# Cross-attention in 16 batches: W_out accumulated in PSUM on y, one batch later

## What was changed

y is no longer formed in the batch it belongs to. Batch b accumulates in one bank, per half, the products of WYX with X and of WY with G of batch b - 1 and then the three products of W_out with the attention output of batch b - 1 (out0, out1). For that X, the WY tensors and the split of G are kept longer, in more buffers. The mask of the attention part goes into the reciprocals (a new load, mrc, and a multiplication, mask_recips), so that VectorE forms R = mask * b_out + bank in one operation. The copy of y by ScalarE and the addition by GpSimd go. The groups of TensorE's list, of ScalarE's exponentials and evictions, and the place of PM and of the second half's output on VectorE change.

```diff
-PLACE = {0: ["bo", "V0", "M", "k0", "k1"], 1: ["A", "V1", "q0", "S"], 2: ["QA", "wo0", "q1", "wo1", "PM"], 3: ["y0", "y1"]}
-ORDER = [name for s in range(NQ) for name in PLACE[s]]
+PLACE = {0: ["bo", "V0", "M", "k0", "k1"], 1: ["A", "V1", "q0", "S"], 2: ["q1", "QA", "out0"], 3: ["PM", "out1"]}
+PLACE_LAST = {0: ["M"], 1: ["A", "out0", "S"], 2: ["QA", "out1", "PM"], 3: ["y0", "y1"]}
...
-        Gh, Gl = sb("Gh", [C, 2, T], F32R), sb("Gl", [C, 2, T], F32R)
-        X = sb("X", [C, T])
+        Gh, Gl = sb("Gh", [C, 3, T], F32R), sb("Gl", [C, 3, T], F32R)
+        X = sb("X", [C, 2, T])
...
-                past(sp, rden_done, at, 2, 0, j + 1)
+                past(sp, rc_masked, at, 2, 0, j + 1)
...
-            def tail(at, j):
-
-                evicted(pool, before(at), f"y{j}")
-                evicted(pool, at, f"wo{j}")
-                r = R[:, HALF * j:HALF * j + HALF]
-                nc.gpsimd.tensor_tensor(r, r, Y[:, nxt(at), HALF * j:HALF * j + HALF], ALU.add).then_inc(added, 1)
...
-                if name in ("y0", "y1"):
-                    j = int(name[1])
-                    past(act, added, at, 2, -2, j + 1)
-                    nc.scalar.copy(Y[:, at.par, HALF * j:HALF * j + HALF], src[:]).then_inc(out_sem(at, name), 1)
...
-                exps(at, 1, 1)
+                exps(at, 1, 1, 2, 3)
                 if more:
                     evict_v(at, 1)
-                exps(at, 1, 2, 3)
-                if more:
                     evict_q(at, 0)
                     narrow_q(at, 0)
                 layer0(at, "S")
                 raw(at, 0)
-                exps(at, 2, 0)
-                layer0(at, "QA")
-                exps(at, 2, 1)
+                exps(at, 2, 0, 1)
                 if more:
                     evict_q(at, 1)
+                layer0(at, "QA")
                 exps(at, 2, 2, 3)
                 if more:
                     narrow_q(at, 1)
-                exps(at, 3, 0, 1, 2)
-                if not is_last(at):
-                    layer0(at, "y0")
-                exps(at, 3, 3)
-                if not is_last(at):
-                    layer0(at, "y1")
+                exps(at, 3, 0, 1, 2, 3)
...
-                masked(at, R[:], j)
+                    past(dve, maskb_in, at, 16, 0, 0)
+                    if at.b() == 1:
+                        evicted(dve, At(0), "bo")
+                src = take(dve, at, f"out{j}")
+                cols = slice(HALF * j, HALF * j + HALF)
+                nc.vector.scalar_tensor_tensor(out=R[:, cols], in0=maskb[:, cols], scalar=bo[:], in1=src[:],
+                                               op0=ALU.mult, op1=ALU.add).then_inc(out_sem(at, f"out{j}"), 1)
...
+            def mask_recips(at, j):
+
+                past(dve, rden_done, at, 2, 0, j + 1)
+                past(dve, mrc_in, at, 16, 0, 16)
+                nc.vector.tensor_tensor(rc[:, j], rc[:, j], mrc[:, j], ALU.mult).then_inc(rc_masked, 1)
...
                 recips(at, 0)
+                mask_recips(at, 0)
                 layer0(at, "turn")
                 maxima(at, 3)
                 if back:
                     tail(at, 0)
+                if is_last(at):
                     tail(at, 1)
-                layer0(at, "PM")
...
...
                     high_od(at, 0)
                 if more:
                     maxima(following(at), 0)
+                    layer0(at, "PM")
+                    if back:
+                        tail(at, 1)
                 if more and has_front(following(at)):
                     high_g(following(at))
...
-            def product(dst, wh, wl, th, tl, stop=True):
-
-                pe.matmul(dst, wh, th, start=True, stop=False)
+            def product(dst, wh, wl, th, tl, start=True, stop=True):
+
+                pe.matmul(dst, wh, th, start=start, stop=False)
...
+            def layer0_out(dst, at, cols):
+
+                if at.b() == 0:
+                    pe.wait_ge(first_split, 2)
+                past(pe, g_split, at, 2, 0, 0)
+                past(pe, x_in, at, 16, 0, 16)
+                evicted(pe, at, "PM")
+                pe.matmul(dst, WYX[:, at.par], X[:, at.par, cols], start=True, stop=False)
+                past(pe, wy_split, at, 1, 0, 1)
+                n = turn_of(at)
+                product(dst, WYh[:, at.par], WYl[:, at.par], Gh[:, n, cols], Gl[:, n, cols], start=False, stop=False)
...
-                dst = put(pe, at, f"wo{j}")
+                dst = put(pe, at, f"out{j}")
+                layer0_out(dst[:], before(at), slice(HALF * j, HALF * j + HALF))
                 past(pe, od_split, at, 2, -1, j + 1)
-                product(dst[:], WOh[:], WOl[:], Odh[:, j], Odl[:, j]).then_inc(ready_sem(at, f"wo{j}"), 1)
+                product(dst[:], WOh[:], WOl[:], Odh[:, j], Odl[:, j], start=False).then_inc(ready_sem(at, f"out{j}"), 1)
```

More of the change, by code:

```diff
@@ L36 @@
 WARM = 6
-BACK = ["wo0", "wo1"]
+BACK = ["out0", "out1"]
 OUTS = {"V0": 2, "V1": 2}
@@ L42, with placed @@
 QT = HALF // 2
+def placed(b):
+    return PLACE_LAST if b == B - 1 else PLACE
 def names_of(b):
@@ L50, in names_of, with program @@
         return []
-    return [name for name in ORDER if name not in ELSEWHERE and not (b == 0 and name in BACK) and not (b == B - 1 and name in FRONT)
-            and not (b > 0 and name == "bo")]
-def program(nc, x, g, xT, gT, mask, mask_ck, w_first, w_second, w_third, wo, out):
+    order = [name for s in range(NQ) for name in placed(b)[s]]
+    return [name for name in order if name not in ELSEWHERE and not (b == 0 and name in BACK) and not (b > 0 and name == "bo")]
+def program(nc, x, g, xT, gT, mask, mask_ck, mask_rc, w_first, w_second, w_third, wo, out):
     with ExitStack() as ctx:
@@ L108, in program @@
         QAsb = Asb
-        WYG, WYX = sb("WYG", [C, C]), sb("WYX", [C, C])
-        WYh, WYl = sb("WYh", [C, C], F32R), sb("WYl", [C, C], F32R)
-        Y = sb("Y", [C, 2, T])
+        WYG, WYX = sb("WYG", [C, 2, C]), sb("WYX", [C, 2, C])
+        WYh, WYl = sb("WYh", [C, 2, C], F32R), sb("WYl", [C, 2, C], F32R)
         qs = sb("qs", [C, T])
@@ L125, in program @@
         PT = sb("PT", [C, 2, CQ, HP, CH])
-        rc = sb("rc", [C, 2, 2 * CH])
+        rc, mrc = sb("rc", [C, 2, 2 * CH]), sb("mrc", [C, 2, 2 * CH])
         rbs = sb("rbs", [C, 2, HALF])
@@ L178, in program @@
         normalised = sem("normalised")
-        rden_done = sem("rden_done")
-        last_mask_in, masked_first = sem("last_mask_in"), sem("masked_first")
+        rden_done, mrc_in, rc_masked = sem("rden_done"), sem("mrc_in"), sem("rc_masked")
+        last_mask_in = sem("last_mask_in")
         last_pv, last_raw, last_rb, last_norm = sem("last_pv"), sem("last_raw"), sem("last_rb"), sem("last_norm")
@@ L184, in program @@
         od_high, od_split = sem("od_high"), sem("od_split")
-        added = sem("added")
         stats_done, aggr_done, ve_done, rstd_done = sem("stats_done"), sem("aggr_done"), sem("ve_done"), sem("rstd_done")
@@ L247, in nxt, with turn_of @@
             return (at.par + 1) % 2
+        def turn_of(at, shift=0):
+            return at.b(shift) % 3
         def batches(body):
@@ L301, in split_g @@
             eng.wait_ge(g_high, 2 if at.b() < 0 else 1 if at.b() == 0 else at.b(2))
-            n, cols = nxt(at), slice(HALF * j, HALF * j + HALF)
-            eng.tensor_tensor(Gl[:, n, cols], G[:, n, cols], as32(Gh[:, n, cols]),
+            n, cols = turn_of(at, 1), slice(HALF * j, HALF * j + HALF)
+            eng.tensor_tensor(Gl[:, n, cols], G[:, nxt(at), cols], as32(Gh[:, n, cols]),
                               ALU.subtract).then_inc(first_split if at.b() < 0 else g_split, 1)
@@ L313, in load_x @@
             def load_x(b):
-                sp.dma_start(X[:], x[b]).then_inc(x_in, 16)
+                sp.dma_start(X[:, b % 2], x[b]).then_inc(x_in, 16)
             def load_turned(b):
@@ L325, in load_mask, with load_mask_rc @@
                 sp.dma_start(maskb[:], mask[b].to_broadcast([C, T])).then_inc(maskb_in, 16)
+            def load_mask_rc(b):
+                sp.dma_start(mrc[:], mask_rc[b].rearrange("p (j q) -> p j q", j=2)).then_inc(mrc_in, 16)
             def keep_recips(at, j):
-                past(sp, rden_done, at, 2, 0, j + 1)
+                past(sp, rc_masked, at, 2, 0, j + 1)
                 sp.dma_start(kept[C * j:C * j + C], rc[:, j]).then_inc(rc_kept[j], 16)
@@ L352, in _ @@
             sp.dma_start(second[:], w_second.rearrange("p (a c) -> p a c", c=C)).then_inc(l0_in, 16)
+            load_mask_rc(0)
             load_x(0)
@@ L370, in body @@
                     load_recips(before(at), 1)
+                    load_mask_rc(at.b())
                 if has_front(at):
@@ L400, in body @@
                         sp.dma_start(Qz[n][h::HR, h, :], qs[h::HR, :]).then_inc(q_spread[n], 16)
-                if back and not is_last(at):
-                    evicted(sp, at, "wo1")
-                    load_mask(at.b())
                 if at.b() == 1:
@@ L406, in body @@
```

(51 more changed lines are left out.)

## The program it belongs to

```python
def _L0(rgb, geo, ...):      # 8 heads of 16 channels, attention between channels
    res_p2r = xca(heads(rgb, wq_rgb), heads(geo, wk_point), heads(geo, wv_point)) @ proj_p2r.T
    res_r2p = xca(heads(geo, wq_point), heads(rgb, wk_rgb), heads(rgb, wv_rgb)) @ proj_r2p.T
    return transpose(rgb + res_p2r) + transpose(geo + res_r2p)     # y, [16, 128, 1024]

def _L1(x, q, k, v, masks, W_in, b_in, W_out, b_out):   # q = k = v = ctx; chunks of 64 tokens
    scores = jnp.einsum('bnqhd,bnkhd->bnhqk', qh, kh) * scale
    scores = scores + jnp.where(km[:, :, None, None, :] > 0, 0.0, NEG)
    attn = jax.nn.softmax(scores, axis=-1)
    out = jnp.einsum('bnhqk,bnkhd->bnqhd', attn, vh).reshape(N, T, C)
    out = out @ W_out.T + b_out
    out = out.transpose(0, 2, 1) * masks + x
    mu = jnp.mean(out, axis=2, keepdims=True)
    var = jnp.mean(jnp.square(out - mu), axis=2, keepdims=True)
    return (out - mu) * jax.lax.rsqrt(var + EPS)

x = _L0(x, ctx, ...)
return _L1(x, ctx, ctx, ctx, mask, ...)
```

## Where the time went without the edit

| | |
|---|---|
| median of 3 runs | 432.04 us (430.51 to 433.64) |
| profiled execution | 432.01 us, span 430.1 us |
| granted TensorE clock | 0.998 of full |
| TensorE / VectorE / ScalarE / GpSimd busy | 95% / 75% / 64% / 63% |
| GpSimd R + Y (L437), 30 times | 1277 ns each |
| VectorE R (L673) / reciprocal (L818) | 751 ns / 952 ns each |
| VectorE Gh cast (L841) | 1126 ns each (679 to 1552) |

### Its profile

The page is one execution under the profiler, slowest core; times in us unless marked ns, Lnnn a source line. Parts: engine busy times, 40 slices in busy tenths (PEclk is TensorE's granted clock), DMA queues, the critical chain, the costliest instruction groups (busy, mean ns, idle before and its releaser), DMA issues.

```text
span 430.1 us, 18552 instructions
## 1 busy us (share of the span) xinstructions
PE 407.9 (95%) x7857; PEld 310.2 (72%) x7857; DVE 323.5 (75%) x588; ACT 276.1 (64%) x644; POOL 272.8 (63%) x263
## 2 busy tenths in 40 slices
PE   8899999999999999999899999999999899999993
PEld 3677768777687777768677787777768677786752
DVE  8976567887688688777777677788767767786784
ACT  8795756758476685756667576685757567575440
POOL 5735565774576767477575665866567575667573
PEclk9999999999999999999999999999999999999999
DMA  7734546447554454745547565364845545553302
GB/s 218 292 106 131 195 156 226 159 133 253 174 205 169 158 203 141 253 137 174 196 121 242 176 189 188 107 232 157 253 156 174 206 142 192 180 197 130 133 32 100
DMA packets 29626, 75.12 MB, mean 175 GB/s; under 512 B 4392, under 2 KB 8872, under 8 KB 29544
## 3 DMA queue, kind: packets, MB, share of 16 engines
q1 hardware_dynamic: 29544, 73.93, 51.0%
HBM read 51.70 MB, written 10.42 MB: 144 GB/s over the span
## 4 chain that ended last, share of the span: by engine, by line
PE 81%; DVE 7%; ACT 6%; issue 4%; POOLq 0%; ACTq 0%; DVEq 0%; POOL 0%
PE sc L1070 15%; PE pv L1102 8%; PE dn L1118 7%; PE misc L987 7%; PE misc L937 6%; PE misc L947 6%; PE misc L978 6%; PE misc L938 5%; PE misc L939 4%; PE mx L1060 3%; PE sc L1084 3%; PE mx L1056 3%; ACT PT L591 3%; DVE R L673 3%; PE misc L953 2%
## 5 line engine op out<-in xcount | busy, mean ns | idle before, releaser
L429 POOL TENSOR_TENSOR mex<-nmx,i2b 128x512 bf16<-128x512 bf16 x127 | 133.9, 1075 | 103.3 <-DVE nmx L806 103.3
L591 ACT ACTIVATE PT<-sc,nb 128x256 f32<-128x256 f32 x256 | 109.2, 476 | 83.4 <-PE sc L1084 82.9
L806 DVE TENSOR_REDUCE nmx<-mx 128x8 bf16<-128x512 f32 x128 | 81.9, 682 | 17.2 <-PE mx L1060 16.5
L1070 PE MATMUL sc<-Qz,ks 64*64 64x128 f32 x2048 | 70.9, 275 | 0.5 <-ACT Qz L534 0.3
L1070 PEld LDWEIGHTS sc<-Qz,ks 64*64 64x64 f32 x2048 | 55.2, 132 | 14.1 <-issue 13.0
L442 POOL TENSOR_TENSOR Odl<-On,Odh 128x512 fp32r<-128x512 f32 x30 | 40.9, 1364 | 26.5 <-DVE Odh L831 26.5
L1102 PEld LDWEIGHTS pv<-PT,Vz 128*32 128x32 f32 x2048 | 32.4, 109 | 28.4 <-ACT PT L591 18.5
L1102 PE MATMUL pv<-PT,Vz 128*32 128x64 f32 x2048 | 45.6, 223 | 3.9 <-ACT PT L591 3.6
L303 POOL TENSOR_TENSOR Gl<-G,Gh 128x512 fp32r<-128x512 f32 x32 | 40.0, 1271 | 4.4 <-DVE Gh L841 4.4
L1118 PE MATMUL dn<-PT,third 128*32 128x128 f32 x1024 | 40.9, 274 | 2.0 <-DVE Kz L784 0.9
L437 POOL TENSOR_TENSOR R<-R,Y 128x512 f32<-128x512 f32 x30 | 38.3, 1277 | 4.6 <-DVE R L673 4.6
(11 more groups left out here) (138 smaller groups left out, 815.0 us busy)
## 6 DMA issues: line engine op xcount, KB each, us to landing
XT<-xT_in SPq DMA_DIRECT2D x16, 512.0 KB, 5.9
GT<-gT_in SPq DMA_DIRECT2D x16, 512.0 KB, 6.7
X<-x_in SPq DMA_DIRECT2D x16, 512.0 KB, 3.4
rbs<-kept SPq DMA_DIRECT2D x31, 256.0 KB
G<-g_in SPq DMA_DIRECT2D x15, 512.0 KB, 4.1
maskb<-mask_in SPq DMA_DIRECT2D x15, 512.0 KB, 4.7
Qz<-qs SPq DMA_DIRECT2D x60, 128.0 KB, 3.2
y_out<-R SPq DMA_DIRECT2D x15, 512.0 KB, 5.6
```

The costliest lines, as they stand in the source:

```text
L429: nc.gpsimd.tensor_tensor(mex[:, n % 2, r], nmx[:, n % 2, r, :, None].to_broadcast([C, 2 * HR, CH]), i2b[:, None, :].to_broadcast([C, 2 * ...
L591: nc.scalar.activation(PT[:, n % 2, c].rearrange("p (r a) q -> p r (a q)", r=RG), SC[:, :, C * c:C * c + C], ACT.Exp, bias=nb[:, col:col + ...
L806: nc.vector.tensor_reduce(nmx[:, n % 2, r, :], MX[r][:].rearrange("p (h k) -> p h k", k=CH), AX_X, ALU.max, negate=True).then_inc(mx_taken, 1)
L1070: ins = pe.matmul(SC[o, r, C * c:C * c + C], ks[k, par, tokens(s, c)], slots(Qz[par][k, :, tokens(s, c)], e), start=(c == 0), stop=False, ...
```

## Timing with the edit

New time over old: 1.0457, so slower.

The changed kernel takes 452.78 us (median of four runs, 450.75 to 454.09) where the kernel before takes 431.58. The ratio is 1.0457 (1.0412 to 1.0502): slower by 21 us, outside the forecast range of 424 to 446. The clock is not the reason: the changed kernel's execution at a granted clock of 0.998, as in the profile before, took 450.75 us. Medians are over all executions of a kernel; ratios leave out those over 1.5% above the fastest of the same kernel.

What follows compares the result with a forecast made beforehand. TensorE, busy 95% of the span, was taken to set the time. Savings of 0.65 us against a 1.1 us stall gave net +0.45 us for 14 batches, +6 us, less 1 us in the last: 437 us, range 424 to 446.

Steps and rivals of the forecast that it cites:

- the cost of VectorE's longer queue: VectorE between normalisation and V0 eviction: added operations free V0 later, stalling TensorE's k0 product, likeliest 1.1 us a batch.
- The loop through memory: Reciprocals' round trip, which VectorE's normalisation waits for: claimed to start 0.35 us later a batch.
- The stall in front of k0: TensorE's k0 product, which takes V0's bank: a new wait of 0.6 to 1.5 us a batch, say 1.1.
- The 0.38 us of the second output bank: Second W_out product on TensorE: no longer waits for VectorE to free its bank, saving 0.38 us a batch.
- The exponentials ahead of V1's eviction: Group two: exponentials no longer queue behind the V1 eviction, saving about 0.3 us a batch.
- The last batch: End of the kernel: an output half fills the wait for A, saving 1 us.
- The way to the other side: Reciprocals return earlier, k0 never waits, 0.65 us a batch kept: 422 us; faster by over 1% given 0.27.

## Review

### Why the prediction was wrong

It forecast slower, and named the place where TensorE would stall first, but it was wrong in size: 437 us (424 to 446) against a measured 452.78. The step that failed is the cost of VectorE's longer queue. It was put at 1.1 us a batch, at one product only, and the runs showed 1.87 us there and a second stall further on. In what follows, V0, k0, QA and PM are products of TensorE's list: V0 and k0 belong to the next batch, QA and PM to layer 0, and VectorE empties the banks of V0 and PM.

**The main cause, foreseen in its place.** The change puts VectorE's four PM operations behind the normalisation, which must wait for the reciprocals' round trip through memory, and so ahead of the V0 eviction that frees the bank for the k0 product. With PM moved back to group three on both engines, where VectorE does it in the idle time ahead of that wait, the kernel took 433.53 us, the same as before the change (ratio 0.9993, 0.9955 to 1.0032, where the changed kernel has 1.0457). With PM moved back on TensorE alone the ratio stayed at 1.0415. So it is the place in VectorE's queue that costs. In the changed kernel k0 waits for V0's eviction 19.1 us in all, and the first group of a batch takes 8.85 us instead of 6.98. The costs of this queue do not add up one by one: with only the masking of the reciprocals left out (0.6 us each, the attention part then unmasked) the changed kernel took 441.93 us (ratio 1.0199), so it gets about half of the loss back too.

**The loop through memory, hardly priced.** The longer queue and the round trip close a loop: VectorE forms the reciprocals later, they come back later, and VectorE stands idle until they do. Its waits for them sum to 44.8 us, against 11.6 before. The chain of work that ended last was 81% TensorE in the kernel before; in the changed one it is 40% VectorE, 25% DMA and 23% TensorE. The forecast put 0.35 us a batch down for the round trip.

**The stall in front of k0, mis-sized.** It was put at 0.6 to 1.5 us a batch, likeliest 1.1; group one grew by 1.87, and by more than 1.5 in all but one of the batches 1 to 14. Worked out from single durations, V0 was to be free 8.9 to 9.8 us after the old start of the normalisation. It came 9.3 us after the new one, and in the stretch shown that start lay 0.6 us later in group four than before (2.35 us after its first scores product against 1.77; medians of batches 2 to 13 are 2.4 and 1.75), where 0.35 was put down for it. The masking took 0.60 us, not 0.3. For the split of PM's result in two, the forecast allowed 0.3 to 1.1 us on the cast (WYh) and 0.3 on the subtraction (WYl); the cast took 0.23 and the subtraction 1.01, so their sum was in the range by the other one of the two. Over 14 batches 0.77 us too little is 11 us.

**The 0.38 us of the second output bank, not kept.** The second product of W_out was no longer to wait for its bank, 0.38 us a batch. That wait did disappear, but groups three and four together still take 12.5 us. QA takes the place: VectorE reaches the transposition of the scores later, since the whole of its queue runs late. TensorE's weight loads wait 9.9 us in all for it, against 4.4 before. A delay of VectorE was reckoned only at the product where it came first. That it doesn't end there is plain from the kernel in which V0's eviction alone was moved ahead: the wait of k0's product fell by 13.9 us, the time only by some 7 (ratio 1.0287), and the wait of QA's product for the turned scores grew from 4.5 to 13.2 us.

**The exponentials ahead of V1's eviction, right.** 0.3 us a batch was forecast for group two; it gained 0.41, from 5.78 to 5.37 us, in the changed kernel and in every variant whose profile is read here.

**The last batch, wrong in sign.** 1 us was to be saved; it takes 28.0 us instead of 24.8. VectorE stood 2.97 us at 428.16 us for the reciprocals of the batch before, right ahead of the scores of layer 0, and QA then waited 1.82 us for VectorE. In the kernel before there was no wait at that place. Against the start of the batch the store of these reciprocals was issued 0.9 us later than before, and the load followed 3.8 us after the store instead of 1.6. Two loads of 512 KB had been issued 2.9 and 1.2 us ahead of the store, where the kernel before has one, 2.0 us ahead; whether they held the store up was not tried. With PM back in group three on both engines this batch still takes 27.5 us.

**The way to the other side.** It was said that k0 never waits if the reciprocals come back earlier. With the normalisation moved behind the maxima and the PM operations, so that VectorE no longer waits for the reciprocals in the steady batches, 440.67 us remain (ratio 1.0169), and k0 still waits 12.6 us in all. Nearly two thirds of the loss were gone, but over a third was not: VectorE then waited for TensorE's maxima.

**What was to be gained at all.** Even with the loss taken out, the change is not faster: 433.53 us. With the masking left out as well, so that the attention part isn't masked, it is 0.6% faster (ratio 0.9938, 0.9893 to 0.9984). Its regular batches then take 24.3 us against 25.3, but the others are longer, and the denominators wait 11.0 us in all for VectorE's maxima. Where the longest of them was read, the reciprocals had come back late. The accumulation in PSUM takes work off GpSimd (43 us) and ScalarE (22 us), and neither of them set the time: in the kernel before they hold 0% and 6% of the chain that ended last.

### What to carry to other kernels

When work is moved to another place in an in-order queue, look for the wait that stands ahead of that place: here the same four operations cost 20 us more just behind a DMA's return than in the idle time ahead of it. Follow a delay once round the loop, as it can come back at the next place where another engine waits for the same queue. An engine that is 75% busy can still set the time, as VectorE did here, if it idles at a wait and is then late for the rest of the batch.

### What the runs showed of the hardware

The small subtraction WYl (128 x 128, two inputs in SBUF) takes 0.29 us where GpSimd is idle and 1.01 us in the changed kernel, where it runs beside GpSimd's spreading of the maxima; it ended at 283.95, and GpSimd's second operation at 283.80:

```profile
281.73 2.07 POOL L441 TENSOR_TENSOR mex<-nmx,i2b 128x512 bf16<-128x512 bf16 x2 [5.45 <-DVE nmx L784]
```

The median of its 16 executions was 1010 ns in the changed kernel and 293 ns both before and with PM back in group three on both engines. The Trainium skill, SBUF — State Buffer, section "Who interferes with whom", says that a VectorE instruction with two inputs in SBUF contends with a GpSimd instruction that reads SBUF. The trace agrees: the operation ends 0.15 us after GpSimd's. The masking, a product of two SBUF tensors too, took 291 ns at least and 598 ns in the median.

The round trip of the reciprocals varies. In the kernel with PM back in group three on both engines and without the masking, the 17 trips that VectorE waited for took between 5.4 and 9.9 us from the issue of the store to the start of the normalisation; 3.9 to 5.9 us of it lie behind the load's issue, and the load's issue came 1.5 to 4.3 us after the store's. What makes single trips long was not tried and stays open.
